# A quantized attention layer: projections in plain fp32, and queries turned tile by tile

### What does this kernel compute?

```python
q = (layernorm(x) @ Wq + bq) * scale      # 16 heads of 16 channels, 1024 tokens in one sequence
k, v = ctx @ Wkv + bkv
q = fq_sym(q, axis=-1); k = fq_sym(k, axis=-1); v = fq_sym(v, axis=tokens)
attn = fq_unsigned(softmax(q @ k.T))      # s = max/255; round(attn/s)*s
x = x + tanh(g_xattn[0]) * ((attn @ v) @ Wp + bp)
x = x + tanh(g_ffn[0]) * moe0(layernorm(x))     # 32 experts, top 8
x = x + tanh(g_xattn[1]) * attention1(layernorm(x), ctx)
x = x + tanh(g_ffn[1]) * moe1(layernorm(x))     # 32 experts, top 6
# fq_sym(x): s = max(abs(x))/127; round(x/s)*s
```

### Which lines change?

The projections multiply the fp32 operands as they are; the high and low parts and the instructions that make them go. `q_rows` moves to memory that lives on into the steps. Only the first query tile is repeated and turned (two half tiles of eight heads) before the block ends; of the other seven, the repeats are made there too, and each of 14 half tiles is turned by eight transposes in bank 1 at the steps in `TURN_AT` and copied by VectorE one step later. The output bias is added to `x` in four pieces on GpSimd at steps 4 to 16. The load of the shared expert weights moves from ahead of the steps to step 76.

```diff
-            q_rows = sb("q_rows", [P, NT * HEADS0, PAIRS, HD0], BF16, prep)
...
+        q_rows = sb("q_rows", [P, NT * HEADS0, PAIRS, HD0], BF16, attention0)
...
-        def mm3(pe, out, l_hi, l_lo, r_hi, r_lo, start=True, stop=True, **kw):
-            pe.matmul(out, l_hi, r_hi, start=start, stop=False, **kw)
-            pe.matmul(out, l_hi, r_lo, start=False, stop=False, **kw)
-            return pe.matmul(out, l_lo, r_hi, start=False, stop=stop, **kw)
...
-        STACK_ON_ACT = [i < FIRST_ACT or i >= FIRST_DVE and i % 5 in (0, 2) for i in range(2 * HEADS0)]
+        STACKS = HEADS0 + 2
+        STACK_ON_ACT = [i not in (8, 9, 10, 13, 14, 16) for i in range(STACKS)]
...
+        def q_turned(t, hh):
+            return qstack[:, t // TH, hh * 8:(hh + 1) * 8, t % TH * P:(t % TH + 1) * P]
         def stack_out(copy, i):
-            ps, h = bank16(4 + i % 4, BF16), i % HEADS0
+            ps = bank16(4 + i % 4, BF16)
             if i < HEADS0:
-                return copy(kstack[:, h, :], ps)
-            return copy(qstack[:, :, h, :], ps.rearrange("p (f n) -> p f n", f=2))
+                return copy(kstack[:, i, :], ps)
+            return copy(q_turned(0, i - HEADS0), ps.rearrange("p (h n) -> p h n", h=8))
+        def q_tile_turned(pe, ps, t, hh):
+            for i in range(8):
+                last = pe.transpose(ps[:, i * P:(i + 1) * P],
+                                    q_rows[:, t * HEADS0 + hh * 8 + i, :, :].rearrange("p r d -> p (r d)"), identb[:, :])
+            return last
...
-                pool.wait_ge(c1["wkv_hi"], 1)
-                pool.tensor_tensor(wkv_lo[:, :, :], wkv_raw, wkv_hi[:, :, :].bitcast(F32),
-                                   ALU.subtract).then_inc(c1["wkv_lo"], 1)
...
-                pool.wait_ge(c1["wq_hi"], 1)
-                pool.tensor_tensor(wq_lo[:, :, :], wq_raw, wq_hi[:, :, :].bitcast(F32),
-                                   ALU.subtract).then_inc(c1["wq_lo"], 1)
...
-                pool.tensor_tensor(x[:, :, :], x[:, :, :], bp_b[:, :].unsqueeze(1).to_broadcast([P, NT, D]), ALU.add)
...
-                act.wait_ge(ld["wkv"], 16)
-                act.activation(wkv_hi[:, :, :], wkv_raw, ACT.Copy).then_inc(c1["wkv_hi"], 1)
-                act.wait_ge(ld["ctxT"], 32)
-                for k in range(KD):
-                    act.activation(actT_hi[:, k, :], ctxT[:, k, :], ACT.Copy).then_inc(c1["ctx_hi"], 1)
-                act.wait_ge(ld["wq"], 16)
-                act.activation(wq_hi[:, :, :], wq_raw, ACT.Copy).then_inc(c1["wq_hi"], 1)
-                for u in range(NT // 2):
-                    norm_apply(act, 2 * u, u, c1["rstd"], c1["xn"])
+                def v_out(u):
+                    c, n = divmod(u, NH)
+                    act.wait_ge(c1["v_ps"], u + 1)
+                    act.activation(vT[:, c, n * BANK:(n + 1) * BANK], bank(2 + u % 2), ACT.Identity,
+                                   bias=bv_c[:, c:c + 1]).then_inc(c1["v_sb"], 1)
+                norm_apply(act, 0, 0, c1["rstd"], c1["xn"])
+                norm_apply(act, 2, 1, c1["rstd"], c1["xn"])
+                act.wait_ge(ld["b"], 80)
+                v_out(0)
+                norm_apply(act, 4, 2, c1["rstd"], c1["xn"])
+                v_out(1)
+                norm_apply(act, 6, 3, c1["rstd"], c1["xn"])
+                v_out(2)
+                v_out(3)
+                for n in range(NH):
+                    for k in range(KD):
+                        u = n * KD + k
+                        act.wait_ge(c1["x_ps"], u + 1)
+                        act.activation(xT[:, k, n * BANK:(n + 1) * BANK], bank(4 + u), ACT.Copy).then_inc(c1["x_sb"], 1)
...
                 act.activation(tgate[:, :], gates[:, :], ACT.Tanh).then_inc(c1["gate"], 1)
...
-                for k in range(KD):
-                    for n in range(NH):
-                        u = k * NH + n
-                        act.wait_ge(c1["x_ps"], u + 1)
-                        act.activation(actT_hi[:, k, n * BANK:(n + 1) * BANK], bank(4 + u),
-                                       ACT.Copy).then_inc(c1["x_hi"], 1)
...
-                stacks(0, FIRST_ACT)
+                stacks(0, 8)
                 act.wait_ge(c1["hat"], 2)
                 act.activation(q_rows[:, :, 0, :], tokh, ACT.Copy).then_inc(c1["high"], 1)
+                stacks(8, 13)
                 act.wait_ge(c1["rest"], 2)
                 act.activation(q_rows[:, :, 3, :], tokh2, ACT.Copy).then_inc(c1["mid"], 1)
-                stacks(FIRST_ACT, 2 * HEADS0)
+                stacks(13, STACKS)
...
-                for k in range(KD):
-                    dve.wait_ge(c1["ctx_hi"], k + 1)
-                    dve.tensor_tensor(actT_lo[:, k, :], ctxT[:, k, :], actT_hi[:, k, :].bitcast(F32),
-                                      ALU.subtract).then_inc(c1["ctx_lo"], 1)
...
-                for k in range(KD):
-                    for n in range(NH):
-                        u = k * NH + n
-                        dve.wait_ge(c1["x_hi"], u + 1)
-                        cut = slice(n * BANK, (n + 1) * BANK)
-                        dve.tensor_tensor(actT_lo[:, k, cut], bank(4 + u), actT_hi[:, k, cut].bitcast(F32),
-                                          ALU.subtract).then_inc(c1["x_lo"], 1)
...
                 dve.wait_ge(c1["v_sb"], KD * NH)
                 step(dve.tensor_reduce(vmax[:, :], vT, AX.X, ALU.max, apply_absolute_value=True))
-                rest(k_rows, (3,), 1)
+                rest(k_rows, 1)
                 step(dve.tensor_scalar(sv[:, :], vmax[:, :], 1.0 / QMAX, SMIN, ALU.mult, ALU.max))
                 dve.reciprocal(vinv[:, :], sv[:, :]).then_inc(c1["v_inv"], 1)
-                lowest(k_rows, 1, (4,), 2, 1)
-                dve.tensor_scalar(out_scale[:, :], sv[:, :], 1.0 / PMAX, None, ALU.mult)
+                repeat(k_rows, (3,), 0)
+                lowest(k_rows, 1, 2, 1)
+                repeat(k_rows, (4,), 1).then_inc(c1["rows"], 1)
+                dve.wait_ge(c1["rows"], 1)
+                dve.wait_ge(c1["low"], 1)
                 for u in range(NT // 2):
                     evacuate(u, NT // 2, c1["q_ps"], c1["q_sb"], bq_b)
                 dve.wait_ge(c1["q_sb"], NT // 2)
                             stack_out(dve.tensor_copy, i).then_inc(c1["st_d"], 1)
...
                 quantize(HD0 ** -0.5)
-                stacks(0, FIRST_ACT + 2)
-                rest(q_rows, (1, 2), 2)
-                stacks(FIRST_ACT + 2, FIRST_DVE)
-                lowest(q_rows, 3, (4, 5), 6, 2)
-                dve.wait_ge(c1["low"], 2)
-                repeat(q_rows, (7,), 6).then_inc(c1["rows"], 1)
-                stacks(FIRST_DVE, HEADS0)
+                stacks(0, 11)
+                rest(q_rows, 2)
                 for c in range(KD):
                     dve.wait_ge(c1["vt_ps"], c + 1)
                     dve.tensor_copy(v16[:, :, c * P:(c + 1) * P],
                                     bank16(2 + c, BF16).rearrange("p (t n) -> p t n", t=NT)).then_inc(c1["v16"], 1)
-                stacks(HEADS0, 2 * HEADS0)
+                stacks(11, 15)
+                dve.tensor_scalar(out_scale[:, :], sv[:, :], 1.0 / PMAX, None, ALU.mult)
+                lowest(q_rows, 3, 6, 2)
+                first, others = slice(0, HEADS0), slice(HEADS0, NT * HEADS0)
+                repeat(q_rows, (1, 2), 0, first)
+                repeat(q_rows, (4, 5), 3, first)
+                dve.wait_ge(c1["low"], 2)
+                repeat(q_rows, (7,), 6, first).then_inc(c1["rows"], 1)
+                repeat(q_rows, (1, 2), 0, others)
+                stacks(15, STACKS)
+                repeat(q_rows, (4, 5), 3, others)
+                repeat(q_rows, (7,), 6, others)
...
-                def project_tokens(w_hi, w_lo, ps, banks, sb_):
+                def project_tokens(act_T, w, ps, banks, sb_, turned=None):
                     for u in range(NT // 2):
                         if u >= banks:
                             pe.wait_ge(sb_, u - banks + 1)
+                        if turned is not None and u % 2 == 0:
+                            pe.wait_ge(turned, KD * (u // 2 + 1))
                         for j in range(2):
                             tt = slice((2 * u + j) * P, (2 * u + j + 1) * P)
                             for k in range(KD):
-                                last = mm3(pe, bank(u % banks)[:, j * D:(j + 1) * D], actT_hi[:, k, tt],
-                                           actT_lo[:, k, tt], w_hi[:, k, 0:D], w_lo[:, k, 0:D],
-                                           start=k == 0, stop=k == KD - 1)
+                                last = pe.matmul(bank(u % banks)[:, j * D:(j + 1) * D], act_T[:, k, tt], w[:, k, 0:D],
+                                                 start=k == 0, stop=k == KD - 1)
                         last.then_inc(ps, 1)
-                pe.wait_ge(c1["wkv_lo"], 1)
-                pe.wait_ge(c1["ctx_lo"], KD)
-                project_tokens(wkv_hi, wkv_lo, c1["k_ps"], 2, c1["k_sb"])
```

(110 more changed lines are left out.)

### Where does the old version spend its time?

The page is one execution under the profiler, slowest core; times in us unless marked ns, Lnnn a source line. Parts: engine busy times, 40 slices in busy tenths (PEclk is TensorE's granted clock), DMA queues, the critical chain, the costliest instruction groups (busy, mean ns, idle before and its releaser), DMA issues.

```text
span 928.8 us, 20263 instructions
## 1 busy us (share of the span) xinstructions
PE 734.7 (79%) x5718; PEld 549.8 (59%) x5759; DVE 538.8 (58%) x1325; ACT 448.4 (48%) x1065; POOL 480.2 (52%) x524
## 2 busy tenths in 40 slices
PE   4636777776677688699999999972878577999965
PEld 4634445454345467577777777752556466888854
DVE  5997886977777464334444444426785543544535
ACT  4445787676566421244444444432666213666640
POOL 4342676588688854033433433336516673666650
PEclk9867777575565589899999999995798798999997
DMA  8902998999999978566566566537902845665537
GB/s 274 380 1 79 175 175 143 155 194 206 199 182 183 221 239 275 185 191 195 183 199 196 180 198 197 179 102 307 355 2 100 210 152 159 199 192 191 188 116 302
DMA packets 221973, 175.53 MB, mean 189 GB/s; under 512 B 146586, under 2 KB 200810, under 8 KB 220842
## 3 DMA queue, kind: packets, MB, share of 16 engines
q1 hardware_dynamic: 207866, 132.52, 56.8%
q0 software_dynamic: 13728, 41.17, 12.2%
q10 hardware_dynamic: 272, 0.52, 0.2%
HBM read 87.92 MB, written 52.69 MB: 151 GB/s over the span
## 4 chain that ended last, share of the span: by engine, by line
PE 40%; DMA 16%; POOL 11%; DVE 8%; issue 8%; ACT 5%; SPq 2%; POOLq 0%; DVEq 0%; ACTq 0%
PE psum L985 15%; PE psum L1018 12%; DMA pT<-p 7%; DMA W<-in_wffn 6%; POOL p L1672 4%; ACT e L1156 4%; PE psum L952 4%; POOL xs_dram L1685 3%; PE psum L997 3%; POOL y_dram L1695 2%; DMA W<-y_dram 2%; DVE nmax L1300 2%; PE psum L856 1%; DMA y_dram<-ybuf,idxi 1%; DVE stats L264 1%
## 5 line engine op out<-in xcount | busy, mean ns | idle before, releaser
L1695 POOL DMA_INDIRECT y_dram<-ybuf,idxi x174 | 167.4, 962 | 227.3 <-ACT ybuf L1205 192.3
L1479 DVE COPY hT<-psum 88x256 f32<-88x256 f32 (+2 forms) x214 | 74.2, 347 | 214.9 <-PE psum L997 212.9
L985 PE MATMUL psum<-W,xTs 128*128 x696 | 192.9, 400 | 0.0
L1300 DVE TENSOR_REDUCE nmax<-psum 128x1 f32<-128x1024 f32 x128 | 153.7, 1220 | 45.4 <-PE psum L856 32.4
L1156 ACT ACTIVATE e<-psum,nmax 128x1024 f32<-128x1024 f32 x128 | 142.6, 1115 | 67.3 <-POOL p L1672 48.7
L1672 POOL TENSOR_SCALAR p<-e 128x1024 f16<-128x1024 f32 x128 | 133.7, 1044 | 73.6 <-ACT e L1156 43.9
L1205 ACT ACTIVATE ybuf<-psum,dot 128x256 f32<-128x256 f32 x174 | 82.5, 474 | 110.7 <-PE psum L1018 110.6
L856 PE MATMUL psum<-kstack,qstack 128*128 128x512 bf16 x215 | 99.2, 541 | 38.8 <-ACT e L1156 31.4
L1685 POOL DMA_INDIRECT xs_dram<-xaug,posi x112 | 109.9, 981 | 37.2 <-issue 32.8
L985 PEld LDWEIGHTS psum<-W,xTs 128*128 128x128 f32 x696 | 114.6, 191 | 20.4 <-issue 0.3
L1195 ACT ACTIVATE sg<-psum 128x176 f32<-128x176 f32 (+2 forms) x214 | 61.1, 285 | 129.9 <-PE psum L985 64.4
(11 more groups left out here) (241 smaller groups left out, 1174.4 us busy)
## 6 DMA issues: line engine op xcount, KB each, us to landing
xs<-xs_dram SPq DMA_DIRECT2D x174, 160.0 KB, 2.4
W<-in_wffn SPq DMA_DIRECT2D x17, 1024.0 KB, 7.4
xs_dram<-zeros SPq DMA_DIRECT2D x2, 5120.0 KB, 26.2
oT<-in_wffn SPq DMA_DIRECT2D x96, 88.0 KB
osb_v<-in_wffn SPq DMA_DIRECT2D x94, 88.0 KB
W<-y_dram SPq DMA_DIRECT2D x6, 1024.0 KB, 6.8
W<-y_dram SPq DMA_DIRECT2D x8, 768.0 KB, 9.1
W<-in_wffn SPq DMA_DIRECT2D x4, 768.0 KB
```

The costliest lines, as they stand in the source:

```text
L985: last = pe.matmul(out, xTs[:, n % 2, k, :], Wv[layer][:, k, :, :, bass.DynSlice(of_block[q][0], 1), :], start=k == 0, stop=k == KD - 1)
L1300: dve.tensor_reduce(nmax[:, s % S_RING:s % S_RING + 1], bank(s_bank(s), 2), AX.X, ALU.max, negate=True).then_inc(c2["max"], 1)
L1695: pool.indirect_dma_start(y_dram[layer][:, :], bass.IndirectOffsetOnAxis(idxi[:, slot:slot + 1], 0), ybuf[:, b % Y_RING, :], None).then_in ...
```

### What were the times without the change?

| what | before |
|---|---|
| time, median of 3 runs | 930.06 us (928.77 to 931.92) |
| profiled execution, its own time | 930.55 us |
| its span | 928.8 us |
| busy: PE, DVE, ACT, POOL | 79%, 58%, 48%, 52% of the span |
| first row maximum of the 128 steps (L1300, DVE) | 84.65 us |
| four subtractions `actT_lo` behind the key quantization (L500, DVE) | 30.17 us, 2.48 us |
| mean granted TensorE clock, 84 to 120 us, 280 to 317 us | 0.76, 0.55 |

### Did it help?

Slower: a run takes 1.6% more time than it did.

| what | before | after |
|---|---|---|
| time, median of 10 runs | 928.20 us (921.98 to 932.06) | 944.24 us (938.54 to 947.21) |
| ratio, after to before | | 1.0165 (95% interval 1.0132 to 1.0199) |
| profiled execution's own time, its span | 930.55, 928.8 us | 949.54, 947.8 us |
| first row maximum of the steps | 84.7 us | 70.9 us |
| row maximum of step 40 | 142.2 us | 145.2 us |

The change makes the kernel 1.65% slower. The profiled execution of the kernel before lies near the upper end of its runs and that of the changed kernel above all of its own, so their spans differ by 19.0 us where the medians differ by 16.0. The table of moments says where to look: the steps start 13.8 us earlier, and by step 40 this whole head start is gone and 3 us more. Forty steps took 57.5 us before (1.44 each) and 74.3 after (1.86 each).

A forecast was written before the change was run, and what follows sets the result against it. VectorE and its exchanges with ScalarE were taken to pace the preparation until 84 us, then 128 attention steps until 317 us. The sum was 930 - 17.5 (preparation) + 5 (steps) = 917.5 us, between 910 and 925.

The forecast's parts named there:

- the preparation end 17.5 us earlier: Preparation before the attention steps: row maxima were to start near 67 us instead of 84.65, 17.5 us earlier.
- The last key eviction: Preparation, key projection: its last eviction, at 20.8 us before, was to come only 2 us earlier.
- The query inverse: Preparation: 4.27 us before, while GpSimd added the output bias; with that addition gone, some 3.5 us were to go.
- From the quantized queries to the first row maximum: End of preparation: 15 us counted from queries quantized at about 52 us to row maxima starting near 67 us.
- charged 5 us in the steps: Attention steps: 5 us charged for fourteen copies (9.7 us of VectorE work), 112 transposes and four GpSimd additions.
- One copy per four steps: Early attention steps: one 0.69 us copy per four steps was to fill VectorE, busy 30.5 of 36 us, nearly up.
- The strongest way to the other side: Attention: DMA and the lowered TensorE clock keep its end fixed, 18 us lost, 933 us; slower had a chance of 0.03.
- Stalls in the score ring at every copy: Attention steps: one of three losses named in the 933 us case, 18 us in all, with no size of its own.
- Later steps: Attention after the first steps: said to be paced by the pT transfers and to hide the rest of the added work.
- Plain fp32 matmuls: Preparation, projections: said to take longer, one reason for taking only 2 us off the last key eviction; no own size.

### Why was the prediction wrong?

The main cause of the measured outcome, 1.65% slower, is the order of the work in VectorE's queue during the steps. The copy of each freshly turned half tile stands one step behind its transposes, ahead of the next row maximum. In TensorE's queue the transposes stand behind scores that wait for the exponential. VectorE stood idle 27.6 us ahead of its 14 copies, the row maxima behind them had to wait as well, and the steps took 23.4 us more from the first row maximum to the last. With the copies alone moved to three steps behind their transposes, all work unchanged, that idle time was nothing, and the kernel took 923.9 us against 931.7 us for the kernel before on the same chip: a ratio of 0.992 in place of 1.0165.

Point by point:

- The prediction had the preparation end 17.5 us earlier: right in kind, 13.8 us in size. The last key eviction was put 2 us earlier and came 1.7 us earlier (18.35 for 20.07). The query inverse took 0.23 us and not 4.27 once GpSimd's bias addition was gone, as forecast. From the quantized queries to the first row maximum 15 us were counted; 14.4 were measured (56.46 to 70.87). The missing 4 us lie in one instruction that I took over unchanged: the last repeat of the keys, 0.69 us before, ran into GpSimd's long pass over the values and took 5.87 us. I had read this kind of collision in the trace for one pair and did not ask which pair the new order would make. With GpSimd's pass held back until the repeat was done, the repeat took 0.68 us and the steps began at 67.0 us and not at 71.4.
- The prediction charged 5 us in the steps for fourteen copies, 112 transposes and four additions: this is the step that failed. The steps took 249.4 us (70.9 to 320.3) against 226.0 (84.7 to 310.7), so 23.4 us more. I summed busy time and left out what each copy would wait for. The account of VectorE closes to about 1 us: 27.6 us idle ahead of copies, 9.7 us of copying, and 12.7 us less idle time ahead of row maxima (30.6 for 43.3) make 24.6. With the copies three steps behind, the steps took 227.3 us, so the work itself costs about 1 us in this trace; leaving out transposes and copies both moved the ratio only from 0.992 to 0.9898, which the intervals do not tell apart. As a price for work, 5 us was even too high.
- One copy per four steps was to fill VectorE nearly up: it never filled. In the first 36 us of the steps VectorE was busy 26.1 us, against 30.5 before. An engine that is less busy after it was given more work is a sign to look for a wait in its queue.
- The strongest way to the other side was that DMA and the lowered TensorE clock keep the end of attention fixed, priced at 933 us. It had the right sign and in the main the wrong mechanism. "Stalls in the score ring at every copy" stood there as one of three causes and comes nearest to what counted, though it was given no price or place of its own. With neither transposes nor copies the kernel took 920.9 us, against 931.7 for the kernel before on the same chip, so the earlier start is carried to the end of the steps (12.4 of 13.4 us), with the delayed load of the shared weights in place. With the transposes alone left in it took 919.5 us, so their load costs nothing that can be seen.
- Later steps were to be paced by the transfers and hide the rest. Of the 23.4 us, 16.8 were lost in the first forty steps, 2.0 from step 40 to 64, and 5.1 from step 64 to 96 (69.7 us for 64.6), where most of the last four turns lie, two steps apart. From step 96 on both kernels take 59 us for the rest. That transfers pace these steps was not tested.
- Plain fp32 matmuls were said to take longer, and they do. The value projection, at full granted clock in both kernels, took 7.03 us as 8 plain matmuls and 5.75 us (19.88 to 25.63) as 24 on split parts. The query projection took 7.14 us in the place of about 8.1, but there the clock differed: it was 1.00 after, and 0.50 for the first 4 of those 8.1 us before. The time did not matter to the steps: the query projection ended at 34.2 us, and VectorE took up its result at 43.97, when the long repeat was done.

Not settled are the 9.4 us behind the steps. Behind the last row maximum the profiled execution of the kernel before took 618.1 us, that of the changed kernel 627.5, of the one with the transposes ahead of the scores 626.3, of the one with later copies 623.4, of the one with transposes and no copies 622.7, and of the one with neither 620.7, though nothing there was changed. Some of it lies in the nine loads of expert weights (51.7 and 53.5 us), the rest is spread over the second attention and the second mixture. One stretch there took 67 us before and 70 after, at a granted clock of 0.86 and 0.82. Each is one trace, and the runs of one kernel differ by 8 to 10 us, so it stays open whether this is a cost of the change.

The collision in the preparation bears on a rule. The Trainium skill, page "SBUF — State Buffer", section "Who interferes with whom", says that a VectorE copy in one of its two-port modes and a GpSimd instruction block each other for the whole instruction, and that whoever starts first decides who waits. The trace agrees: the repeat that began at 38.06 us, inside GpSimd's pass of 36.09 to 43.38, ended at 43.93, 0.55 us behind the end of the pass, where alone it took 0.68.

### What carries over to other kernels?

Work that is handed from one engine to another and back needs a distance in both queues: place the instruction that takes the result so late in its queue that the one that makes it, with all that stands ahead of it and what that waits for, is done. Price an addition to a full pipeline by the wait it may bring in at its place, not by its busy time alone; here the place was worth 2.45% of the kernel, and the work 0.2%, which is within the noise. When a reorder moves a VectorE copy next to a long GpSimd pass, read both timelines side by side for the new overlap.

### What did the runs show of the hardware that was not expected?

One SBUF copy of 128x2048 bf16 elements on VectorE took 0.68 us with GpSimd idle (at 38.67 us, in the kernel with GpSimd's pass held back) and 5.87 us when it began during a 7.29 us GpSimd pass. That pass too was longer than apart from VectorE's work on the keys (7.29 against 5.39 us); it began at 36.09 us, during a VectorE subtraction that ran until 38.14. The granted TensorE clock did not go with the time: in the first 36 us of the steps it was 0.69 in the changed kernel and 0.64 in the one with neither transposes nor copies in the steps, whose ratio to the kernel before was 0.9898 and not 1.0165.

```profile
71.00:107.00 36.00, 26.41 (x332) 13.62 (x337) 29.28 (x27) 27.71 (x47) 28.92 (x27) 0.64 0.86 147
```

This is the windows view of the kernel with neither, from 71 to 107 us: the columns behind GpSimd's are the granted clock, the DMA share and GB/s.
